# Q-K product and values of the first attention layer: their place among the first tiles, and their PSUM banks

### What is the reference?

```python
def layer0_attention(x, adj):                 # x: 2048 x 128, after _layernorm
    q, k, v = x @ Wq.T + bq, x @ Wk.T + bk, x @ Wv.T + bv
    scores = q @ k.T / sqrt(128)
    scores = where(adj > 0, scores, -9e15)
    return elu(softmax(scores) @ v)

def reference(x, adj, ...):
    x = x + layer0_attention(_layernorm(x), adj)
    x = x + layer0_moe(_layernorm(x))         # 8 experts, top 2, gelu
    x = x + layer1_graph_attention(_layernorm(x), adj)
    x = x + layer1_moe(_layernorm(x))         # 8 experts, top 2, relu
    return x
```

### What does the change do?

`t` of groups 1, 2 and 3 is no longer made at the ends of tiles 0, 1 and 2, but after the second quarter of tiles 2, 5 and 9; groups 2 and 3 then use bank 6, when the pair that lay in it has been read by ScalarE. `v` of the four groups alternates between banks 6 and 7, so that a product waits for the `v` two before it. Its ScalarE half moves ahead of the spills of tiles 0 and 1, and its VectorE half goes between or behind the spills.

```diff
-        W_BANK, V_BANK, T_BANK = 7, 6, 7
+        W_BANK, V_BANK = 7, 6
+        V_BANKS, T_BANKS = (6, 7, 6, 7), (7, 7, 6, 6)
+        T_AT = {2: 1, 5: 2, 9: 3}
...
-        def t_pe(pe, g):
+        def t_pe(pe, g, *bank_free):
...
             else:
-                pe.wait_ge(t_lo, g)
+                pe.wait_ge(v_lo, GROUPS)
+            held(pe, *bank_free)
...
         def v_pe(pe, g):
             pe.wait_ge(post.lo_done, g + 1)
-            if g > 0:
-                pe.wait_ge(v_lo, g)
+            if g == 1:
+                pe.wait_ge(t_lo, 1)
+            if g > 1:
+                pe.wait_ge(v_lo, g - 1)
...
+        def resting(n):
+            pair = n // 2 - 2
+            return 6 + pair % 2, (at[0].s["normed"], PAIR * (pair + 1))
...
         def attention_pe(pe):
...
-                    if g == 0 and u == 0:
-                        v_pe(pe, 2)
+                    if g == 0 and u < 2:
+                        v_pe(pe, 2 + u)
                     for q in range(QUARTERS):
...
-                    if g == 0 and u == 0:
-                        v_pe(pe, 3)
-                    if g == 0 and u < GROUPS - 1:
-                        t_pe(pe, u + 1)
+                        if q == 1 and GROUP * g + u in T_AT:
+                            n = GROUP * g + u
+                            t_pe(pe, T_AT[n], *(resting(n)[1:] if n > 2 else ()))
...
         def attention_dve(dve):
...
             v_dve(dve, 0)
-            v_dve(dve, 1)
...
                     if g == 0 and u == 0:
-                        v_dve(dve, 2)
+                        v_dve(dve, 1)
                     spill(dve, "dve", A, g, u, (0, 1))
+                    if g == 0 and u == 1:
+                        v_dve(dve, 3)
...
+                    if GROUP * g + u in T_AT:
+                        t_dve(dve, T_AT[GROUP * g + u])
                     spill(dve, "dve", A, g, u, (2, 3))
                     if g == 0 and u == 0:
-                        v_dve(dve, 3)
-                    if g == 0 and u < GROUPS - 1:
-                        t_dve(dve, u + 1)
+                        v_dve(dve, 2)
...
         def attention_act(act):
...
             v_act(act, 1)
-            v_act(act, 2)
...
+                    if g == 0 and u < 2:
+                        v_act(act, 2 + u)
                     for q in range(QUARTERS):
                         spill(act, "act", A, g, u, (q,))
+                        if q == 1 and GROUP * g + u in T_AT:
+                            t_act(act, T_AT[GROUP * g + u])
...
-                    if g == 0 and u == 0:
-                        v_act(act, 3)
-                    if g == 0 and u < GROUPS - 1:
-                        t_act(act, u + 1)
```

More of the change, by code:

```diff
@@ L361, in t_pe @@
             else:
-                pe.wait_ge(t_lo, g)
+                pe.wait_ge(v_lo, GROUPS)
+            held(pe, *bank_free)
             for n, (s, t) in enumerate(SPLIT3):
-                mm = pe.matmul(bank[T_BANK][:, :], qk_v[:, s, 0:D], xT[:, g, t, :], start=n == 0, stop=n == 2)
+                mm = pe.matmul(bank[T_BANKS[g]][:, :], qk_v[:, s, 0:D], xT[:, g, t, :], start=n == 0, stop=n == 2)
             mm.then_inc(t_ready, 1)
@@ L369, in t_act @@
             act.wait_ge(t_ready, g + 1)
-            act.activation(tT[:, 0, g * GW:(g + 1) * GW], bank[T_BANK][:, :], ACT.Copy, scale=QSCALE / WSCALE)\
+            act.activation(tT[:, 0, g * GW:(g + 1) * GW], bank[T_BANKS[g]][:, :], ACT.Copy, scale=QSCALE / WSCALE)\
                .then_inc(t_hi, 1)
@@ L376, in t_dve @@
             dve.wait_ge(t_hi, g + 1)
-            dve.scalar_tensor_tensor(tT[:, 1, mine], bank[T_BANK][:, :], QSCALE / WSCALE, tT[:, 0, mine],
+            dve.scalar_tensor_tensor(tT[:, 1, mine], bank[T_BANKS[g]][:, :], QSCALE / WSCALE, tT[:, 0, mine],
                                      ALU.mult, ALU.subtract).then_inc(t_lo, 1)
@@ L382, in v_pe @@
             pe.wait_ge(post.lo_done, g + 1)
-            if g > 0:
-                pe.wait_ge(v_lo, g)
+            if g == 1:
+                pe.wait_ge(t_lo, 1)
+            if g > 1:
+                pe.wait_ge(v_lo, g - 1)
             for u in range(GROUP):
                 for n, (s, t) in enumerate(SPLIT3):
-                    mm = pe.matmul(bank[V_BANK][:, u * P:(u + 1) * P], xT[:, g, s, u * P:(u + 1) * P],
+                    mm = pe.matmul(bank[V_BANKS[g]][:, u * P:(u + 1) * P], xT[:, g, s, u * P:(u + 1) * P],
                                    qk_v[:, t, D:2 * D], start=n == 0, stop=n == 2)
@@ L393, in v_act @@
             act.wait_ge(v_ready, g + 1)
-            act.activation(v16[:, GROUP * g:GROUP * (g + 1), 0, :], tiles_of(V_BANK), ACT.Copy, scale=1.0 / WSCALE)\
+            act.activation(v16[:, GROUP * g:GROUP * (g + 1), 0, :], tiles_of(V_BANKS[g]), ACT.Copy, scale=1.0 / WSCALE)\
                .then_inc(v_hi, 1)
@@ L400, in v_dve @@
             dve.wait_ge(v_hi, g + 1)
-            dve.scalar_tensor_tensor(v16[:, mine, 1, :], tiles_of(V_BANK), 1.0 / WSCALE, v16[:, mine, 0, :],
+            dve.scalar_tensor_tensor(v16[:, mine, 1, :], tiles_of(V_BANKS[g]), 1.0 / WSCALE, v16[:, mine, 0, :],
                                      ALU.mult, ALU.subtract).then_inc(v_lo, 1)
```

### What did one profiled run look like?

One profiled execution on the slowest core, in us unless ns is written; L12 is line 12 of the kernel. 1 busy time (PEld: TensorE's weight loads), 2 busy tenths in 40 slices (PEclk: granted clock), 3 DMA queues, 4 the chain that ended last, 5 costly groups with the idle time before them and its releaser, 6 DMA issues. The chain is left out here.

```text
span 278.6 us, 4712 instructions; the slowest of 8 cores (277.3 to 278.8 us)
## 1 busy us (share of the span) xinstructions
PE 237.3 (85%) x1544; PEld 159.6 (57%) x1544; DVE 197.1 (71%) x614; ACT 154.6 (55%) x267; POOL 108.9 (39%) x120
## 2 busy tenths in 40 slices
PE   2675859989999999999969869977999988793895
PEld 1442535667777676677747624443544534693695
DVE  1856876698898989998947347878578485467433
ACT  1453455646757577767677344653643725962442
POOL 2899704555545353453240160077075051021000
PEclk9998997999999999999999986999999999999599
DMA  6866454216444343680000000000000000000000
GB/s 171 251 208 223 156 171 155 76 78 228 154 151 153 151 151 151 193 263 2 2 0 0 2 1 0 0 2 0 0 4 0 1 0 2 0 1 0 2 0 19
DMA packets 6796, 21.76 MB, mean 78 GB/s; under 512 B 1491, under 2 KB 4214, under 8 KB 4470
## 3 DMA queue, kind: packets, MB, share of 16 engines
q1 hardware_dynamic: 6624, 21.28, 23.0%
q10 hardware_dynamic: 150, 0.20, 0.3%
HBM read 21.35 MB, written 0.13 MB: 77 GB/s over the span
## 5 line engine op out<-in xcount | busy, mean ns | idle before, releaser
L436 POOL TENSOR_SCALAR mask_slot<-slotA 128x1024 bf16<-128x1024 int32 x14 | 50.9, 3634 | 51.3 <-DVE mx L482 51.1
L523 ACT ACTIVATE pT<-bank 128x512 f16<-128x512 f32 x64 | 38.0, 597 | 40.0 <-PE bank L505 39.7
L545 PE MATMUL bank<-pT,v 128*128 128x256 f16 x384 | 51.4, 273 | 0.0
L518 DVE TENSOR_TENSOR pT<-bank,pT 128x512 f16<-128x512 f32 x64 | 42.6, 685 | 11.9 <-ACT pT L523 11.2
L459 PE MATMUL bank<-xT,tT 128*128 128x512 f16 x192 | 47.4, 398 | 0.7 <-DVE xT L325 0.7
L505 PE MATMUL bank<-ident,z 128*128 128x128 f32 x256 | 38.8, 276 | 10.1 <-DVE pT L518 8.1
L545 PEld LDWEIGHTS bank<-pT,v 128*128 128x128 f16 x384 | 37.6, 98 | 3.9
L505 PEld LDWEIGHTS bank<-ident,z 128*128 128x128 f32 x256 | 29.8, 141 | 16.0 <-issue 10.6
L482 DVE CUSTOM_DVE_ANT_0 z<-bank,mask_slot 128x512 f32<-128x512 f32 x56 | 35.2, 683 | 0.6
L814 PE MATMUL bank<-hid_ring,w2a 128*128 128x512 f32 x64 | 34.1, 615 | 1.2 <-DVE hid_ring L803 1.1
L494 ACT ACTIVATE z<-z,neg_max 128x2048 f32<-128x2048 f32 x16 | 31.9, 1993 | 2.6 <-DVE neg_max L486 2.6
(11 more groups left out here) (211 smaller groups left out, 360.6 us busy)
## 6 DMA issues: line engine op xcount, KB each, us to landing
slotA<-in_adj SPq DMA_DIRECT2D x16, 1024.0 KB, 6.1
x<-in_x SPq DMA_DIRECT2D x4, 256.0 KB, 5.3
w1b_raw<-in_w1b SPq DMA_DIRECT2D x1, 1024.0 KB, 10.9
w2b<-in_w2b SPq DMA_DIRECT2D x1, 1024.0 KB, 13.2
raw<-in_w1a SPq DMA_DIRECT2D x1, 512.0 KB, 7.8
w2a<-in_w2a SPq DMA_DIRECT2D x1, 512.0 KB, 7.8
raw<-in_wqkv ACTq DMA_DIRECT2D x1, 192.0 KB, 4.5
out<-x SPq DMA_DIRECT2D x1, 128.0 KB, 1.9
```

Of the source, the lines that this page charges most:

```text
L436: return eng.tensor_scalar(mask_of(n)[:, cols], adj_slot[:, n % ADJ_RING, cols], 0.0, MASKED, ALU.is_le, ALU.mult)
L518: eng.tensor_tensor(pT16[:, u // 2, keys, 1, rows], src, pT16[:, u // 2, keys, 0, rows], ALU.subtract).then_inc(A.s[f"spilled{q % 2}"], 1)
L523: eng.activation(pT16[:, u // 2, keys, 0, rows], src, ACT.Copy).then_inc(A.s["spilled_hi"], 1)
L545: mm = pe.matmul(bank[6 + w][:, 0:PAIR * P], v16[:, j, s, :], pT16[:, w, j, t, :], start=j == 0 and n == 0, stop=j == TILES - 1 and n == 2)
```

### How fast was the old version?

| | before |
|---|---|
| time, median of 3 runs | 280.96 us (280.15 to 281.22) |
| the profiled execution's own time | 281.16 us |
| its span on the slowest core | 278.6 us |
| TensorE busy (weight loads apart) | 237.3 us, 85% |
| VectorE busy | 197.1 us, 71% |
| ScalarE busy | 154.6 us, 55% |
| GpSimd busy | 108.9 us, 39% |

### What was predicted before the run?

It took the order of work to limit the first tiles and TensorE the later attention. 6.0 us and 2.5 us less, about 1.5 us given back, made 7 us less: 281.0 to 274.0 us, range 270.8 to 278.3.

### Did it help?

Faster: a run takes 3.2% less time than it did.

| | before | after |
|---|---|---|
| time, median | 281.09 us (280.15 to 282.26) | 271.88 us (271.79 to 272.88) |
| ratio to before | | 0.9678, 95% interval 0.9635 to 0.9721 |
| span of the profiled execution, slowest core | 278.8 us | 270.0 us |
| TensorE busy (weight loads apart) | 237.3 us, 85% | 234.2 us, 87% |
| VectorE busy | 197.1 us | 196.4 us |

The change made the kernel 9.1 us faster (0.0322 of 281.09; by the interval 7.8 to 10.3 us). The forecast was 7 us less, 274.0 us, within 270.8 to 278.3.

The account below looks back on a forecast made before the run.

Parts of the forecast that it names:

- VectorE waits among the first tiles for halves that ScalarE makes behind an exponential: First tiles: VectorE idles 1.64 and 1.78 us for ScalarE's half of v, queued behind a 2 us exponential; the change removes this.
- The pace of the later tiles as the measure of what the first could reach: Tiles 0 to 4: at the 7.29 us a tile of tiles 4 to 13, 35.12 us would become 29.16, 6.0 us less.
- Tiles 0 and 1 have no weighted values, I put 2.5 us on it: Tiles 0 and 1: without weighted values to compute, they can be quicker than the later pace, by 2.5 us.
- Two products of t in full tiles give back about 1.5 us: Later tiles where TensorE is full: the moved t of groups 2 and 3 costs about 1.5 us of the gain.
- The rival, that the t work in full tiles or the masks eat the lead: Later tiles: t work holding the spilling engines, and masks coming no faster, eat the lead; about 283 us; chance of slower 0.04.
- the granted clock of 0.85: First tiles, 23 to 27 us: TensorE busy 1.95 of 4 us at this clock; no time was put on it.

### Why was the prediction right?

The forecast was faster by 7 us, 274.0 us, because VectorE waits among the first tiles for halves that ScalarE makes behind an exponential. The kernel became 9.1 us faster (271.88 us; 7.8 to 10.3 by the interval). Mechanism and direction were right, and one term was too small.

**The main cause.** The first four tiles, from tile 0's maximum to tile 4's, took 35.12 us and take 24.44 us. Before, VectorE stood idle 1.6 to 1.8 us at 24.9 us and again at the ends of tiles 0, 1 and 2, 7.0 us in all. Each time ScalarE had a 2 us exponential ahead of the 0.6 us half of v or t that VectorE waited for, and the next tile's maximum, the spills and TensorE's turns stood behind VectorE. After the change none of these waits is left: VectorE's idle time in these tiles fell from 9.5 to 0.7 us, and its busy time from 25.63 to 23.77 us, mostly because two t went to later tiles. The waits at the tile ends come back when the pieces are put back: with t alone at its old places the kernel took 276.49 us and had three waits of 1.18, 1.60 and 1.78 us; with only v of the last group behind the exponential it took 275.08 us and had one of 1.18 us. The wait at 24.9 us wasn't put back by itself; there the second bank for v is needed as well as the new order (see the bank below). The exponential's length agrees with the Trainium skill, "ScalarE: Activation LUTs", What ACT_TABLE_LOAD costs, which gives about 1990 ns for 2048 elements with a pointer operand as bias; the trace has 1.99 us.

**The parts don't add up.** v changed alone gains 4.6 us, t moved alone 2.2 us, both 9.1 us. Between the maxima of tiles 0 and 4, 2.7 us are gained only by both together. 1.3 us of them are shown to be one wait with two pieces behind it: at the end of tile 0 the last v and t of group 1 waited for the same exponential. Whichever of the two stays, the wait stays: from tile 1's maximum to tile 2's it is 9.03 us with t there and 9.03 us with v there, against 7.16 us with neither and 10.12 us with both. The other 1.3 us lie in the two tiles behind, where the kernel with t moved alone still had TensorE at its low clock: it made tile 3's scores in 4.44 us and not 2.75, and VectorE waited 0.91 us for them. That the clock accounts for all of that part is argued, not shown.

**The pace of the later tiles as the measure of what the first could reach (6.0 us less): too slow a measure.** Four tiles at 7.29 us each would take 29.16 us, and the first four took 24.44 us. In the later tiles TensorE sets the pace. Up to tile 3's maximum, with the waits gone, VectorE does: it is busy for 17.20 of 17.30 us there, and only from tile 3 to 4 is TensorE full (7.14 of 7.14 us). VectorE's work before the change would have given a closer size: 25.63 us busy in the four tiles, less 0.7 us for each of the two t that leave, is 24.2 us.

**"Tiles 0 and 1 have no weighted values, I put 2.5 us on it": the step that was off.** No row stood behind that size. Four tiles took 24.44 us, so the term was 4.7 us. 3.4 us of it lie between tiles 0 and 1, which took only 3.86 us, since VectorE worked on the next maximum without a break from 24.8 us on and TensorE's scores, made from 23.23 us, came in time. Another 1.0 us lies between tiles 2 and 3 (6.28 us).

**"Two products of t in full tiles give back about 1.5 us": near, 1.2 us.** From tile 5 to 7 the maxima are 15.73 us apart, before 15.14; from tile 9 to 11 15.51 and 14.91: 0.6 us for each t, the width of its work on one engine. The lead shrinks by another 0.3 us between tiles 4 and 5, where no t is made; with it 10.66 us of lead become 9.16 by tile 15.

**The rival, that the t work in full tiles or the masks eat the lead (283 us): it didn't happen.** TensorE had no wait for the resting bank in tile 5 or 9, and GpSimd still stood idle 3.0 us and more ahead of each mask from 48 us on. The DMA moved more where the kernel now runs faster, 263 and 207 GB/s in the two stretches from 27 to 43 us, where it had moved 146 and 149.

**What the prediction left out: the clock.** It named the granted clock of 0.85 but put no time on it. Filling TensorE's two longest idle times with products that nobody reads, and changing nothing else, held the clock at 1.00 and made the kernel before 1.5 us faster (ratio 0.9945, 0.9929 to 0.9960), while VectorE's waits for ScalarE stayed. So the low clock by itself was worth 1.5 us in the kernel before, against 9.1 us for the change. In the changed kernel the clock stays at 1.00 among the first tiles without such products. With t moved alone VectorE waited twice, 0.44 and 0.47 us, for scores made at the low clock; so the clock's share inside the 9.1 us isn't parted from the waits exactly, and it may be somewhat over or under 1.5 us.

**The bank.** A second bank for v under the old order gained 1.0 us (ratio 0.9965); taken from the changed kernel it costs 5.6 us (277.23 us), since the new order puts VectorE's reading of v behind the next maximum and TensorE's next v ahead of the turns. Order and bank also hide one another between tiles 0 and 1: that stretch took 7.45 us before, 7.50 us with the new order and one bank (VectorE then waits 2.48 us for scores instead of 1.64 us for ScalarE), and 3.86 us with both. So the bank is by itself worth little, but it isn't a detail: the new order without it gains only 3.5 us of the 9.1.

### What carries over to other kernels?

Where an engine with time to spare waits behind a long instruction of another, look for the short piece that stands behind the long one in program order: moving v's 0.6 us half ahead of the next spills, and its reader behind the next maximum, gave 4.6 us with the second bank that this needs, and moving the work on t to later tiles gave 2.2 us. Two pieces that wait for the same long instruction hide one another, so moving either one shows only part of the gain; judge them together. A second buffer is to be judged together with the order that it allows: here it was worth 1.0 us under the old order and 5.6 us under the new. And to forecast how fast a stretch becomes when its waits go, add up each engine's work in that very stretch: the busiest is the limit there (VectorE, 24.2 us by the trace before, 24.44 measured), and it needn't be the one that sets the pace later.

### What did the runs show of the hardware?

- TensorE's clock after an idle time. In the kernel before, after 2.34 us idle ahead of v of group 1, the 12 products of a tile's scores took 4.44 us from 25.72 us on; the granted clock was 0.85 from 23 to 27 us and 0.86 from 27 to 35 us, each a mean over a stretch with both levels in it (2.4 and 1.2 GHz). At the full clock the same 12 take 2.75 us. The Trainium skill, "TensorE: Matmul & The Clock Gate", Wait — 56ns, not 53.3ns?, gives 426.7 ns from start to start at 512 columns for the lower level and, by its rule for the higher, 512 columns in 213 ns and 2.5 ns more. By that, an estimate: 12 would take 5.1 and 2.6 us. The trace agrees at the full clock: 2.59 us from the start of a tile's scores at 35.31 us to the next product behind them at 37.90 us. For the slow dozen the same span is 4.27 us, a mixture of both levels.
- The length of the idle time alone doesn't tell whether it costs the clock. With v of group 3 put back, TensorE was idle 3.07 us at 35 to 38 us and the granted clock from 35 to 43 us was 1.00; with t moved alone it was idle 3.07 us at 38.6 to 41.7 us, and the clock from 43 to 51 us was 0.80:

```profile
35.00:43.00 8.00, 5.00 (x31) 3.09 (x32) 7.75 (x24) 4.21 (x7) 3.63 (x1) 1.00 0.47 159
```

```profile
43.00:51.00 8.00, 8.00 (x46) 5.03 (x45) 6.47 (x16) 4.66 (x7) 4.45 (x2) 0.80 0.49 136
```

A shorter one cost it too: with v changed and t at its old places TensorE was idle 2.41 us, at 35.1 to 37.6 us, and the clock from 35 to 43 us was 0.79:

```profile
37.55 1.38 PE L511 MATMUL bank<-ident,z 128*128 128x128 f32 x8 [2.41 <-DVE pT L524]
```

```profile
35.00:43.00 8.00, 5.59 (x23) 2.63 (x22) 6.37 (x16) 4.53 (x7) 3.63 (x1) 0.79 0.44 144
```

What made the difference was not tried. The line with 0.80 also shows a trap: TensorE is busy for 8.00 of 8.00 us there, and part of that is only the slower clock.
